# The last four experts of a routed feed-forward stage: operands kept side by side, and the output finished by token groups

## The diff under test

The operands of the last four experts get places of their own: four pairs of `w2` halves (two of them in the buffers of the first-layer weights) and four pairs of `act` halves (two of them in `k_hi` and `k_pad`, which the attention used). The gate product of these experts is written in place over `hid`. ScalarE's order in these experts is another: the squares of the first two come ahead of the work for the expert before them. The second layers of the four experts no longer run one expert after the other. For the first 512 tokens all four experts are added, for both halves of the output; then the other 512 tokens follow in two groups of 256, each for one half of the output at a time; the last group of 256 collects the four experts in banks 6 and 7 and is added to the earlier sums by VectorE. Copies, transposes, residual adds and stores of a token group stand between the matmuls of the later groups. The output is stored in five parts instead of four.

```diff
 HALF = 512
+QUARTER = 256
 EPS = 1e-5
...
         y = x_all
+        w2_last = ((w1_hi[0], w1_lo[0]), (w1_hi[1], w1_lo[1]), (w2_hi[0], w2_lo[0]), (w2_hi[1], w2_lo[1]))
+        act_last = [(k_hi[:, n * B // 2:(n + 1) * B // 2, :].rearrange("p b d -> p (b d)"),
+                     k_pad[n][:, :, :, :].rearrange("p h k d -> p (h k d)")) for n in range(2)] +                    [(act_hi[n][:, :], act_lo[n][:, :]) for n in range(2)]
         gate_dram = nc.dram_tensor("gate_scratch", [EXPERTS, T], F32, kind="Internal").ap()
...
         sums_done = sem("sums_done")
-        ffnT_ready = [sem(f"ffnT_ready{n}") for n in range(2)]
+        first_copied, sums_copied, sums_added = sem("first_copied"), sem("sums_copied"), sem("sums_added")
         yT_done, y_ready, y_stored = sem("yT_done"), sem("y_ready"), sem("y_stored")
...
         FINAL = (ALL - SHARED - AHEAD) // STEPS
+        TURN_BANK = ((4, 4), (5, 5), (0, 0), (2, 4))
+        Y_PARTS = ((0, 0, C), (1, 0, C), (2, 0, C), (3, 0, 1), (3, 1, 1))
         LOOP_E = (1, FINAL)
...
             return isinstance(i, int) and expert(i, j) < AHEAD
+
+        def in_last(i, j):
+
+            return isinstance(i, int) and i == FINAL and j >= 0
 
...
             weights2(FINAL, STEPS - 1)
-            for n in range(B // 2):
-                sp.wait_ge(y_ready, n + 1)
-                sp.dma_start(out[:, 2 * n:2 * n + 2, :], y[:, 2 * n:2 * n + 2, :]).then_inc(y_stored, 16)
-            sp.wait_ge(y_stored, 16 * (B // 2))
+            for k, (n, c, w) in enumerate(Y_PARTS):
+                cols = slice(c * P, (c + w) * P)
+                sp.wait_ge(y_ready, k + 1)
+                sp.dma_start(out[:, 2 * n:2 * n + 2, cols], y[:, 2 * n:2 * n + 2, cols]).then_inc(y_stored, 16)
+            sp.wait_ge(y_stored, 16 * len(Y_PARTS))
 
...
 
-            def turn_sums(h):
-
-                pe.wait_ge(ffnT_ready[h], C)
-                for n in range(2 * h, 2 * h + 2):
+            def turn_sums(n, cs):
+
+                for c in cs:
                     for m in range(2):
                         b = 2 * n + m
-                        for c in range(C):
-                            last = pe.transpose(ps[:, 4 + n, (2 * m + c) * P:(2 * m + c + 1) * P],
-                                                ffnT[:, c, b * P:(b + 1) * P], ident)
-                    last.then_inc(yT_done, 1)
+                        last = pe.transpose(ps[:, TURN_BANK[n][c], (2 * m + c) * P:(2 * m + c + 1) * P],
+                                            ffnT[:, c, b * P:(b + 1) * P], ident)
+                last.then_inc(yT_done, 1)
 
...
                 first = isinstance(e, int) and e == 0
-                final = isinstance(e, int) and e == ALL - 1
                 for h in range(2):
                     toks = slice(h * HALF, (h + 1) * HALF)
                     for c in range(C):
                         for k, (w, a) in enumerate(((w2_hi, act_hi), (w2_hi, act_lo), (w2_lo, act_hi))):
                             last = pe.matmul(ps[:, 2 * c + h, :], w[p][:, c, :], a[p][:, toks],
-                                             start=first and k == 0, stop=final and k == 2)
-                        if final:
-                            last.then_inc(sums_done, 1)
-                if not final:
-                    last.then_inc(l2_done, 1)
+                                             start=first and k == 0, stop=False)
+                last.then_inc(l2_done, 1)
+
+            def last_sums(j, c, first, end):
+
+                (w_hi, w_lo), (a_hi, a_lo) = w2_last[j], act_last[j]
+                third = first > HALF
+                bank, at = (6 + c, 0) if third else (2 * c + first // HALF, first % HALF)
+                for k, (w, a) in enumerate(((w_hi, a_hi), (w_hi, a_lo), (w_lo, a_hi))):
+                    last = pe.matmul(ps[:, bank, at:at + end - first], w[:, c, :], a[:, first:end],
+                                     start=third and j == 0 and k == 0, stop=j == STEPS - 1 and k == 2)
+                if j == STEPS - 1:
+                    last.then_inc(sums_done, 1)
 
...
             experts(FINAL, range(STEPS - 1))
-            for j in range(AHEAD):
-                layer2(FINAL, j)
-            for h in range(2):
-                turn_sums(h)
+            for j in range(STEPS):
+                pe.wait_ge(w2_ready, expert(FINAL, j) + 1)
+                pe.wait_ge(act_ready, expert(FINAL, j) + 1)
+                for c in range(C):
+                    last_sums(j, c, 0, HALF)
+            for j in range(STEPS):
+                last_sums(j, 0, HALF, HALF + QUARTER)
+            pe.wait_ge(first_copied, 1)
+            pe.wait_ge(sums_copied, 1)
+            turn_sums(0, (0, 1))
+            turn_sums(1, (0, 1))
+            for j in range(STEPS):
+                last_sums(j, 1, HALF, HALF + QUARTER)
+            for j in range(STEPS):
+                last_sums(j, 0, HALF + QUARTER, T)
+            pe.wait_ge(sums_copied, 3)
+            turn_sums(2, (0, 1))
+            for j in range(STEPS):
+                if j == 2:
+                    pe.wait_ge(sums_added, 1)
+                    turn_sums(3, (0,))
+                last_sums(j, 1, HALF + QUARTER, T)
+            pe.wait_ge(sums_added, 2)
+            turn_sums(3, (1,))
 
...
                 eng.wait_ge(w2_loaded[j % 2], 16 * (turn(i, j) + 1))
+                if in_last(i, j):
+                    eng.wait_ge(*((l1_done, expert(i, j + 2) + 1) if j < 2 else (l2_done, expert(i, j - 4) + 1)))
+                    eng.activation(w2_last[j][0][:, :, :], w2_raw[j % 2][:, :, :], ACT.Copy).then_inc(w2_hi_ready, 1)
+                    return
                 wait_reuse(eng, l2_done, expert(i, j) - 1)
...
                 eng.wait_ge(act_done, e + 1)
+                if in_last(i, j):
+                    if j >= 2:
+                        eng.wait_ge(l2_done, expert(i, j - 4) + 1)
+                    eng.activation(act_last[j][0], hid[:, (SHARED + j) % AHEAD, :], ACT.Copy).then_inc(act_hi_ready, 1)
+                    return
                 wait_reuse(eng, l2_done, e - 1)
...
                 experts(i)
-            experts(FINAL, range(STEPS - 2))
+            for j in range(STEPS - 2):
+                w1_hi_of(FINAL, j + 2)
+                relu_of(FINAL, j)
+                w2_hi_of(FINAL, j - 3)
+                act_hi_of(FINAL, j - 3)
+                square_of(FINAL, j - 2)
+            relu_of(FINAL, 2)
+            square_of(FINAL, 0)
+            square_of(FINAL, 1)
+            w2_hi_of(FINAL, -1)
+            act_hi_of(FINAL, -1)
             square_of(FINAL, 2)
-            for j in range(1, STEPS):
+            w2_hi_of(FINAL, 0)
+            act_hi_of(FINAL, 0)
+            w2_hi_of(FINAL, 1)
+            act_hi_of(FINAL, 1)
+            relu_of(FINAL, 3)
+            square_of(FINAL, 3)
+            for j in (2, 3):
                 w2_hi_of(FINAL, j)
                 act_hi_of(FINAL, j)
-                if j == 1:
-                    square_of(FINAL, 3)
-            for h in range(2):
-                eng.wait_ge(sums_done, C * h + 2)
-                eng.activation(ffnT[:, 1, h * HALF:(h + 1) * HALF], ps[:, 2 + h, :], ACT.Copy).then_inc(ffnT_ready[h], 1)
+            eng.wait_ge(sums_done, 2)
+            eng.activation(ffnT[:, 1, 0:HALF], ps[:, 2, :], ACT.Copy).then_inc(sums_copied, 1)
+            for c in range(C):
+                eng.wait_ge(sums_done, 3 + c)
+                eng.activation(ffnT[:, c, HALF:], ps[:, 2 * c + 1, :], ACT.Copy).then_inc(sums_copied, 1)
 
...
                 dve.wait_ge(loaded, 16 * fills)
+                if in_last(i, j):
+                    dve.tensor_tensor(hid[:, slot, :], hid[:, slot, :], gates, ALU.mult).then_inc(act_done, 1)
+                    return
                 dve.wait_ge(act_ready, e - 1)
                 dve.tensor_tensor(act[p][:, :], hid[:, slot, :], gates, ALU.mult).then_inc(act_done, 1)
 
             def activation_lo(i, j):
                 p = j % 2
                 dve.wait_ge(act_hi_ready, expert(i, j) + 1)
+                if in_last(i, j):
+                    hi, lo = act_last[j]
+                    dve.tensor_tensor(lo, hid[:, (SHARED + j) % AHEAD, :], hi.bitcast(F32), ALU.subtract).then_inc(act_ready, 1)
+                    return
                 dve.tensor_tensor(act_lo[p][:, :], act[p][:, :], act_hi[p][:, :].bitcast(F32), ALU.subtract) \
...
                     activation_lo(i, j - 3)
-            for j in range(-2, STEPS):
+            for j in (-2, -1):
                 gated(FINAL, j)
                 activation_lo(FINAL, j - 1)
-            activation_lo(FINAL, STEPS - 1)
-            for h in range(2):
-                dve.wait_ge(sums_done, C * h + 1)
-                dve.tensor_copy(ffnT[:, 0, h * HALF:(h + 1) * HALF], ps[:, h, :]).then_inc(ffnT_ready[h], 1)
-            for n in range(B // 2):
-                dve.wait_ge(yT_done, n + 1)
```

(32 more changed lines are left out.)

## The program it belongs to

```python
def _L0_xattn_ref(q, k, v):            # 32 query heads, 8 key heads of 8
    scores = jnp.einsum('bkgsd,bktd->bkgst', qh, kh) / scale
    weights = jax.nn.softmax(scores, axis=-1)
    out = jnp.einsum('bkgst,bktd->bkgsd', weights, vh)
...
def _L0_ffn_ref(hidden_tensor, Wr, br, W1, W2, Ws1, Ws2):   # 1024 tokens of 256, 32 experts of 128
    idx, w = _route(xf, Wr, br)        # 6 experts of 32 for each token
    gate = jnp.zeros((T, E), w.dtype).at[jnp.arange(T)[:, None], idx].add(w)
    def step(acc, ew):
        w1, w2, g = ew
        h = jnp.square(jax.nn.relu(xf @ w1.T)) @ w2.T
        return (acc + g[:, None] * h, None)
    acc, _ = jax.lax.scan(step, jnp.zeros_like(xf), (W1, W2, gate.T))
    shared = jnp.square(jax.nn.relu(hidden_tensor @ Ws1.T)) @ Ws2.T
    return shared + moe_out
...
x = x + _L0_xattn_ref(_layernorm(x, axis=-1), ctx_512, ctx_512)
x = x + _L0_ffn_ref(_layernorm(x, axis=-1), ...)
```

## Baseline

| what | value |
|---|---|
| time, median of 3 (lowest to highest) | 300.02 us (299.28 to 302.64) |
| the profiled execution: its own time, its span | 301.93 us, 300.1 us |
| TensorE (PE) busy | 280.8 us, 94% |
| ScalarE (ACT), VectorE (DVE), GpSimd (POOL) busy | 191.4, 184.5, 118.1 us |
| chain that ended last: second layer (L507), first layer (L477) | 29%, 27% |
| chain that ended last: PE, DVE, ACT | 74%, 12%, 4% |
| PE busy and granted clock, 272 to 276 us | 4.00 of 4.00 us, 1.00 |
| the same, 276 to 280 us | 3.03 of 4.00 us |
| the same, 280 to 284 us | 2.74 of 4.00 us, 0.70 |
| the same, 284 to 288 us | 4.00 of 4.00 us, 0.87 |
| the same, 296 us to the end | 0.21 of 4.10 us |

### Profiler output for the unedited kernel

How to read it: one execution, slowest core, us unless ns; L and a number is a source line. 1 busy time by engine, 2 the same in 40 slices (tenths; PEclk the granted TensorE clock), 3 DMA queues, 4 the chain that set the end, 5 groups by cost and what they waited for, 6 DMA issues and landing times.

```text
span 300.1 us, 4532 instructions
## 1 busy us (share of the span) xinstructions
PE 280.8 (94%) x1322; PEld 206.6 (69%) x1322; DVE 184.5 (61%) x316; ACT 191.4 (64%) x301; POOL 118.1 (39%) x186
## 2 busy tenths in 40 slices
PE   8498989999998998999999999999999999999794
PEld 6374555555445776788888888888888888888573
DVE  3988976779738795466446456355365364463834
ACT  4377886878785456486666765765765766666531
POOL 2765896556253172253323323332332332221210
PEclk9779999999999999999999999999999999999799
DMA  5910000000012001574533433444444335732103
GB/s 170 239 61 2 1 2 2 0 0 0 0 35 73 0 20 52 200 219 144 174 129 128 165 137 118 164 140 146 134 140 161 125 134 165 255 110 82 38 0 140
DMA packets 16430, 30.05 MB, mean 100 GB/s; under 512 B 2368, under 2 KB 11200, under 8 KB 16288
## 3 DMA queue, kind: packets, MB, share of 16 engines
q1 hardware_dynamic: 16272, 29.69, 30.5%
q10 hardware_dynamic: 144, 0.20, 0.2%
HBM read 28.70 MB, written 1.18 MB: 100 GB/s over the span
## 4 chain that ended last, share of the span: by engine, by line
PE 74%; DVE 12%; ACT 4%; issue 4%; POOL 4%; DMA 1%; DVEq 0%; ACTq 0%; POOLq 0%
PE ps L507 29%; PE ps L477 27%; PE ps L376 5%; PE ps L345 4%; PE ps L365 3%; DVE shift L884 2%; PE ps L326 1%; DMA x_all<-x_in 1%; ACT probs L611 1%; PE ps L416 1%; PE ps L354 1%; DVE xn L843 1%; POOL q_lo L1228 1%; POOL w_lo L1195 1%; PE ps L438 1%
## 5 line engine op out<-in xcount | busy, mean ns | idle before, releaser
L1106 DVE TENSOR_TENSOR act<-probs,gate_bc 128x1024 f32<-128x1024 f32 x30 | 37.2, 1240 | 80.1 <-ACT probs L670 72.4
L1111 DVE TENSOR_TENSOR act_lo<-act,act_hi 128x1024 fp32r<-128x1024 f32 x33 | 54.4, 1648 | 3.6 <-ACT act_hi L682 3.6
L507 PE MATMUL ps<-act_hi,w_hi 128*128 128x512 f32 x136 | 54.0, 397 | 2.4 <-DVE act_lo L1111 2.2
L1195 POOL TENSOR_TENSOR w_lo<-w_raw,w_hi 128x256 fp32r<-128x256 f32 x32 | 31.7, 990 | 59.4 <-ACT w_hi L652 59.4
L507 PE MATMUL ps<-act_lo,w_hi 128*128 128x512 f32 x136 | 54.0, 397 | 0.0
L507 PE MATMUL ps<-act_hi,w_lo 128*128 128x512 f32 x136 | 53.7, 395 | 0.0
L1200 POOL TENSOR_TENSOR w_lo<-w_raw,w_hi 128x256 fp32r<-128x256 f32 x34 | 26.9, 790 | 63.6 <-ACT w_hi L657 63.6
L477 PE MATMUL ps<-xT_hi,w_hi 128*128 128x512 f32 x128 | 51.0, 398 | 0.5 <-POOL w_lo L1195 0.5
L477 PE MATMUL ps<-xT_lo,w_hi 128*128 128x512 f32 x128 | 50.6, 396 | 0.0
L477 PE MATMUL ps<-xT_hi,w_lo 128*128 128x512 f32 x128 | 50.6, 395 | 0.0
L884 DVE TENSOR_REDUCE shift<-ps 128x4 f32<-128x512 f32 x64 | 42.6, 681 | 10.2 <-PE ps L345 9.3
(11 more groups left out here) (126 smaller groups left out, 354.8 us busy)
## 6 DMA issues: line engine op xcount, KB each, us to landing
gate_bc<-gate_scratch SPq DMA_DIRECT2D x30, 512.0 KB, 3.6
w_raw<-w_in SPq DMA_DIRECT2D x68, 128.0 KB, 2.1
v_all<-v_in SPq DMA_DIRECT2D x1, 1024.0 KB, 10.2
krep<-gate_scratch SPq DMA_DIRECT2D x2, 512.0 KB, 4.5
out<-x_all SPq DMA_DIRECT2D x4, 256.0 KB, 2.2
x_all<-x_in SPq DMA_DIRECT2D x1, 768.0 KB, 5.6
krep<-krep_in SPq DMA_DIRECT2D x4, 144.0 KB
x_all<-x_in SPq DMA_DIRECT2D x1, 256.0 KB, 3.7
```

Of the source, the lines that this page charges most:

```text
L507: last = pe.matmul(ps[:, 2 * c + h, :], w[p][:, c, :], a[p][:, toks], start=first and k == 0, stop=final and k == 2)
L1106: dve.tensor_tensor(act[p][:, :], hid[:, slot, :], gates, ALU.mult).then_inc(act_done, 1)
L1111: dve.tensor_tensor(act_lo[p][:, :], act[p][:, :], act_hi[p][:, :].bitcast(F32), ALU.subtract) \
L1195: pool.tensor_tensor(lo[:, :, :], w1_raw[j % 2][:, :, :], hi[:, :, :].bitcast(F32), ALU.subtract) \
```

## Expected

TensorE was taken to bound the kernel where the change acts, its matmul chain broken by one pause. 300.0 - 4.0 + 1.2 + 0.1 gave about 297.3, smaller pieces 297.0 us; range 295.0 to 299.3.

## On the chip

Run time went down by 0.86%.

| | before | after |
|---|---|---|
| time, median (lowest to highest), 13 executions each | 300.34 us (299.10 to 302.64) | 298.03 us (297.51 to 298.64) |
| ratio, with 95% interval | | 0.9914 (0.9890 to 0.9939) |
| the profiled execution: its time, its span | 301.93, 300.1 us | 297.59, 295.8 us |
| from the start of the last matmul ahead of the last 48 second-layer matmuls (or what replaced them) to the end of the span | 278.64 to 300.1: 21.5 us | 277.73 to 295.8: 18.1 us |

The kernel became faster by 0.9%, 2.3 us by the medians. The two profiled executions differ by 4.3 us. Of this, 0.9 us arose earlier, where the change does nothing (the last matmul ahead of the last 48 started at 278.64 and 277.73), and 3.4 us behind that point.

A forecast was written before the change was run, and what follows sets the result against it.

The forecast's parts named there:

- The pause goes: TensorE after the last first-layer matmuls: its 2.23 us idle wait for VectorE's split vanishes, all four operands being there.
- What the pause hung on: Ahead of VectorE's split: it hangs on act_hi at 276.73, two squares and two gate products in a row.
- The clock loss, 1.60 us: Matmuls behind the pause: 24 take 7.32 us, the next 24 5.72 us, clock at 0.70 between; 1.60 us removed.
- Matmuls of 256 columns: Last second layers: 24 of 48 matmuls become 48 of 256 columns, estimated 0.14 us each, 6.7 against 5.5, +1.2 us.
- The tail: End of sums to end of adds: 2.95 us becomes about 1.5 us, with 1.55 us of turns between sums; +0.1 us.
- smaller pieces: Final store and add: smaller pieces take the forecast from about 297.3 to 297.0 us.
- The other side: Last second layers: 256-column matmuls at 0.19 us (+3.6 us), 1 us pause, low clock; about 301.5 us; slower by over 1% 0.04.
- the short hole of 0.13 us: TensorE at 288.58, among the last second-layer matmuls: a hole of 0.13 us, counted as removed.

## Review

### Why the prediction was right and where it went wrong

The main cause of the outcome is the pause of TensorE ahead of the last four second layers. It was 2.23 us long in both traces of the kernel before, and behind it the granted clock fell to about 0.70; by their mean granted clock, 23 of 42 executions had such a fall and 19 did not. The earlier order on ScalarE and VectorE, in-place gate products and two more pairs of buffers for each operand nearly remove the pause. With them alone, sums and tail as before, the kernel took 297.2 us (median of eight executions), 1.4% less than the kernel before measured beside it (301.1 and 301.5 us). The other half of the change, the sums by token groups, gave about 0.9 us of that back, and the whole change took 298.03 us against 300.34 us. The prediction was 297.0 us in a range of 295.0 to 299.3 us, so the direction and the range held. It gave the largest chance, 0.50, to a gain over 1%, and 0.46 to the band in which the measured 0.9% lies. Point by point:

- **The pause goes.** Said: all 2.23 us, as all four experts' operands are there in time, the last two with only tenths of a microsecond to spare. Measured: 0.84 us is left, ahead of the third expert. This step failed. VectorE has no idle time for 10 us before it, and four of its last six operations take 1.76 us instead of 1.22 us while GpSimd subtracts weights beside it. With GpSimd's subtractions cut to 8 of 128 columns the pause was gone and the part from the last matmul ahead of these second layers to the end was 1.0 us shorter. The prediction had no term for this, though the page before gives 1648 ns as the mean of VectorE's split, against 1240 ns for its gate product of the same size. It had no term either for the wait for the gates (1.02 us ahead of those 10 us), whose share no run tested. The Trainium skill, "SBUF — State Buffer", section "Who interferes with whom", says that a VectorE instruction with two inputs in SBUF contends with a GpSimd instruction that reads SBUF. The trace agrees (1.76 against 1.22 us, and 3.39 us for two subtractions of 0.73 us).
- **What the pause hung on.** Said: a rounding on ScalarE, then two squares and two gate products in a row, then the split. The chain of waits has one of each between the rounding and the split: a square of 0.96 us on ScalarE and a gate product of 1.23 us on VectorE. The second of each comes later and does not delay this split. The remedy was right all the same: with the old order on both engines and the rest of the change in place, the kernel took 300.57 us instead of 298.03.
- **Why the early operand matters more after the change.** By token groups the third expert's operand is wanted after 12 matmuls (2.8 us), expert by expert after 24 (5.5 us). The kernel with the same operands but sums expert by expert ran all 48 matmuls in 11.1 us with no pause.
- **The clock loss, 1.60 us.** Said: it is removed. It was, in the trace: the 24 matmuls of 512 columns behind the pause took 7.32 us before, and the granted clock of 0.70 is now 1.00. The step that failed is that this was taken off the median of 300.0 us as if every execution paid it. The profiled execution took 301.93 us, near the top of the spread; in the executions with a mean clock of 0.986 or more the kernel before took 299.6 us (median) and in the others 301.5 us. So the change gains 1.6 us against the first and 3.5 us against the second, and the median shows a mixture. With the pause filled by ten matmuls whose result nothing reads the kernel took 299.74 us, and none of ten executions had the low clock.
- **Matmuls of 256 columns.** Said: 0.14 us each, +1.2 us for 48. Measured: 0.12 us (24 in 2.86 us), 5.7 us against 5.5 us for the 24 of 512 columns, +0.2 us. This term was mis-sized by 1 us. It was an estimate between the pace of short matmuls (0.10 to 0.11 us) and the record of a weight load (0.19 us); but the loads, still recorded at 0.19 us each, also start 0.12 us apart, so their recorded length was no bound on the pace. By the Trainium skill, "TensorE: Matmul & The Clock Gate", section "Back-to-back issue gap", an isolated 256-column matmul at full clock has a gap of about 0.109 us (an estimate by its formula). The trace, 0.12 us, lies near it, although here the matmuls follow each other with a weight load for each.
- **The tail.** Said: 2.95 us between the last sum and the last add become 1.5 us, with 1.55 us of turns put between sums, +0.1 us. Measured: 1.4 and 1.53 us. Right. The last store, half the size, took the end from 2.7 to 2.4 us behind the last add; the prediction had kept its 2.7 us and allowed 0.3 us for smaller pieces.
- **The other side.** The strongest case, 0.19 us a matmul and a pause of 1 us with the low clock behind it, 301.5 us (its terms make rather 302.0: 297.0, 2.4 for the matmuls, 1.0 for the pause, 1.6 for the clock), did not come: the pause nearly did (0.84 us), the other two did not.

In the two traces the terms make: pause -1.4, first 24 matmuls -1.7 (7.32 us against 5.6 us for 24 of 512 columns), the short hole of 0.13 us that stood ahead of the last 24 matmuls -0.1, 256 columns +0.2, tail 0.0, store -0.3; together -3.3 us of the 3.4 us measured. The prediction had -3.0 us in all. That it came so near is luck in part: 0.8 us too much taken off for the pause, and 1 us too much added for the 256 columns, cancel. Without the 1.7 us of the clock the terms make 1.6 us, which is the gain over the executions of the kernel before that kept the high clock.

### What to carry to other kernels

Reordering the consumer's work so that it wants operands sooner is only free if the producers have slack: count the wanted-by time of each operand against a producer that is slowed by its neighbour, not against its best duration. Interleaving a tail moves the turns and adds between matmuls, where they still cost TensorE time; here, once its own pause was gone, the part from the last matmul ahead of the last second layers to the end was 17.0 us against 17.2 us without interleaving, too little for one and two traces to call a gain, and the simpler half of the change alone was the faster kernel. Before a cost read from one profile is taken off a median, compare the profiled execution's time and mean clock with the spread of all executions.

### What the runs showed of the hardware

- The same kernel ran in two distinct groups without any change in the program: 299.1 to 300.3 us at a mean granted clock of 0.986 to 0.993, and 301.0 to 303.1 us at 0.980 to 0.983. In both traces of it the clock was 1.00 up to a pause of 2.23 us and 0.69 to 0.70 in the 4 us from 280 us on.
- Shorter pauses left the clock at 1.00 in the traces taken: 0.84 us after the change, and 1.71 and 1.16 us within 3 us of each other with the old order on ScalarE and VectorE. None of the ten executions of that kernel had a mean clock below 0.987.
- With half the columns, and still a weight load for each matmul, matmuls start 0.12 us apart instead of 0.23.
- VectorE and GpSimd slow each other in both directions: 1.22 to 1.76 us on VectorE, 0.73 to 1.7 us on GpSimd. A GpSimd subtraction of 16 elements in each partition did not lengthen VectorE's operation (1.24 us).
